# Attention and FP4 feed-forward layer on one core: head buffers prepared and loaded during projection, FFN weights turned in the last head group, another order of loads and maxima

## The chip, the cores and the metric

The kernel runs on one core of one Trainium2 chip. The metric is the device time of one launch in microseconds (us), the median of several runs. Every time below comes from those runs or from one profiled execution.

## The reference

Input x is (4, 2048, 256) in f32. Sixteen heads of 16 columns attend in blocks of 64: the first block of queries looks at all keys, every other block at its own block and its two neighbours. Then comes a gated feed-forward part whose inputs and weights are rounded to FP4 in blocks of 16.

```python
q, k, v = (x @ W + b, split into 16 heads, for W in Wq, Wk, Wv)
out0 = softmax(q[block 0] @ k.T * scale) @ v                  # all 2048 keys
outw = softmax(q[block i] @ k[i-1, i, i+1].T * scale) @ v     # 192 keys
x = layernorm(x + concat(out0, outw) @ Wo + bo)
h = silu(fp4(x) @ fp4(w_gate).T) * (fp4(x) @ fp4(w_up).T)     # 704 columns
x = layernorm(x + fp4(h) @ fp4(w_down).T)
```

## The kernel before

Three functions run one after the other: `project`, `attend`, `finish`. Each is one block of instruction streams, one stream for each engine, and a block ends when all its streams and its DMAs have ended. All DMAs are issued by SyncE (SP), in the order of its code, on one queue. Nearly all products are made as three f32r products of a high and a low part.

`project` goes over 16 tiles of 512 tokens. For each it loads x (512 KB), transposes it on TensorE, makes queries, keys and values, and stores high and low parts of queries and keys to `parts` in HBM (4 x 512 KB) and the values to `v_scr` (2 x 272 KB). SP's step s issues the load of tile s and then the stores of tile s-2. In steps 2 to 7 VectorE and GpSimd (POOL) round the three FFN weights to FP4 (`scale_weight`, `round_weight`, L250 and L252) and SP stores them in `wq_scr`.

`attend` goes over 32 groups of 2 heads of one batch. There are three sets of buffers (`q_in`, `qs`, `ks`, `vals`), and a group g uses set g % 3. Before their first use they are zeroed (`zero_buffer`, L463), and six extra rows in each head are filled with marks that mask other blocks. POOL builds these marks in `prob` (L558), and SP copies them with small DMAs (L471 to L475). A group is loaded with 6 DMAs for queries (L485, 128 KB each, 16 partitions), 6 for keys (L493) and 2 for values (L500, L501). POOL copies `q_in` to `qs` in another order (`spread`, L588).

A group needs two passes over its scores. The first takes the maxima: 20 units of TensorE (`max_unit`, L615 and L619), each reduced on VectorE (`take_max`, L818, L826). The maxima are joined, turned by TensorE (`turn_maxima`, L701), split into a high and a low part on VectorE (`split_maxima`, L836, L838), and four small DMAs (`maxima`, L509) write them as rows into `qs`. Only then can the second pass start: ten units (`exp_unit`, L630), each followed by an Exp on ScalarE (L785), and products with the values (L647), turned and normalised one group later (`turn_values`, L694; `normalise`, L844, L847; `store`, L513).

The passes overlap. While group g is in its second pass, TensorE works in a fixed order on units 8 to 19 of the maxima of g+1 and then on units 0 to 7 of g+2 (`EARLY` is 8). The max units alternate between two PSUM banks, so unit v waits for the reduction of unit v-2. Two places of that order matter here. TensorE's:

```python
max_over_next(0, 2)          # group g+2
if ahead >= 1:
    turn_maxima(g + 1, nbuf)
exp_unit(g, buf, 6)
```

and SP's order in one group: `load_k(g + 2)`, `store(g - 1, 0)`, `load_v(g + 2)`, `store(g - 1, 1)`, `load_q(g + 3)`, `maxima(g + 1)`.

`finish` first has a block of its own (L970 to L984): it loads `Wo` (256 KB), its bias `bob` and the three rounded weights (768, 768 and 704 KB), and turns the rounded weights in 12 steps. A step has up to four transposes on TensorE, one high part on ScalarE and one low part on VectorE. A second block goes over 64 tiles of 128 tokens with the output projection, the norms, the rounding and the FFN. The change leaves that second block as it is but for a few presets.

Of the kernel before, what the change touches and what calls it, by code (L numbers as in the profile page):

```python
# [15 lines left out]

# [35 lines left out]

Q_PART = (0, 1, 0)
K_PART = (0, 0, 1)

# [64 lines left out]
def project(nc, x, wq, bq, wk, bk, wv, bv, w_gate, w_up, w_down, parts, v_scr, wq_scr):  # L120
# [7 lines left out]
    with ExitStack() as ctx:  # L128
# [3 lines left out]
        ident = sb("ident", [P, P], F32)  # L132
# [8 lines left out]
        part_hi, part_lo = sb("part_hi", [P, 2, QK, TOK], F32R), sb("part_lo", [P, 2, QK, TOK], F32R)  # L141
        v_out = sb("v_out", [P, 2, HG, SUB, GH * VC], F32)
        raw = [sb(f"raw_{n}", [P, W_COLS[w]], F32) for w, n in enumerate("gud")]
        rounded = [sb(f"rounded_{n}", [P, W_COLS[w]], F32) for w, n in enumerate("gud")]
# [6 lines left out]
        ident_ready = sem("ident_ready")  # L151
# [16 lines left out]
        PEEL = 10  # L168
        wblocks = lambda a: a.rearrange("p (b q) -> p b q", q=QB)
# [7 lines left out]
        def _(sp):  # L177
# [18 lines left out]
            def store_weight(w):  # L196
                sp.wait_ge(scaled, w + 1)
                sp.dma_start(wq_scr[:, W_AT[w]:W_AT[w] + W_COLS[w]], rounded[w][:]).then_inc(w_stored, 16)
# [32 lines left out]
            run_steps(sp, TILES, 2, step, peel=PEEL)  # L231
# [5 lines left out]
        def _(pool):  # L237
# [3 lines left out]
            for i in range(2):  # L241
                pool.wait_ge(v_ones, 1)
                pool.memset(raw[i][FL:P, (FC - 1) * D:], 0.0).then_inc(zeroed, 1)
                pool.wait_ge(zeroed, i + 1)

            def round_weight(w):

                n, m = rounded[w][:], magics[w % 2][:, 0:W_COLS[w]]
# [6 lines left out]
            def step(at):  # L255
                if (t := at(0)) and isinstance(t.n, int) and t.n - 2 in WEIGHT_AT:
                    round_weight(WEIGHT_AT.index(t.n - 2))
            run_steps(pool, TILES, 1, step, peel=PEEL)

# [57 lines left out]
        def _(dve):  # L317
# [6 lines left out]
            def scale_weight(w, half_):  # L324
# [3 lines left out]
                n, m = rounded[w][:], magics[w % 2][:, 0:cols]  # L328
# [48 lines left out]
def attend(nc, parts, v_scr, attn_scr):  # L377
# [10 lines left out]
    BUFS = 3  # L388
    EARLY = 8
    M_AT = len(Q_PART) * DH  # L390
    MARK_AT = M_AT + 2
    MARKS = 4
    HROWS = P // GH
    UNSEEN = -2.0 ** 100
    with ExitStack() as ctx:
# [3 lines left out]
        ident = sb("ident", [P, P], F32)  # L399
        q_in = [sb(f"q_in{i}", [P, N], F32) for i in range(BUFS)]  # L400
        qs = [sb(f"qs{i}", [P, NBLK, GH, BLK], F32R) for i in range(BUFS)]
        ks = [sb(f"ks{i}", [P, N + 2 * BLK], F32R) for i in range(BUFS)]
        vals = [sb(f"vals{i}", [P, PAIRS + 1, GH, VC], F32) for i in range(BUFS)]
# [12 lines left out]
        ident_ready, o_zeroed = sem("ident_ready"), sem("o_zeroed")  # L416
        patterns = sem("patterns")
        buf_zeroed = [sem(f"buf_zeroed{i}") for i in range(BUFS)]
        marked = [sem(f"marked{i}") for i in range(BUFS)]
        q_loaded = [sem(f"q_loaded{i}") for i in range(BUFS)]  # L420
        k_loaded = [sem(f"k_loaded{i}") for i in range(BUFS)]
        q_spread = sem("q_spread")
        v_in = [sem(f"v_in{i}") for i in range(BUFS)]
# [5 lines left out]
        QK_LOADS = GH * len(Q_PART)  # L429
        V_LOADS, M_LOADS, MARK_LOADS = 2, GH * 2, GH * 3  # L430
        SPLITS, ZEROED, PATTERNS = 3, 4, 7
        block = ctx.enter_context(nc.Block())


        flat = prob[:].rearrange("p u n -> p (u n)")
        ones, k_marks, q_marks = flat[0:2, 0:N], flat[0:MARKS, N:2 * N], flat[0:MARKS, 2 * N:3 * N]

        blocks = prob[:].rearrange("p u (b j i) -> p u b j i", j=GH, i=BLK)
        qk_g = parts.rearrange("s t b c (h r) n -> s t (b c h) r n", r=GROWS)
# [18 lines left out]
        def zero_buffer(eng, i):  # L458

            for n, dst in enumerate((q_in[i][:], ks[i][:].bitcast(F32), vals[i][:], qs[i][:].bitcast(F32))):  # L460
                if n:
                    eng.wait_ge(buf_zeroed[i], n)
# [911 lines left out]
```

## Time and profile before

| | us |
|---|---|
| median of 3 runs (lowest, highest) | 1423.29 (1419.87, 1439.92) |
| the profiled execution | 1428.59 |
| its span, first to last instruction | 1426.6 |
| `project` | 0 to 190 |
| `attend`, of which before its first exponential unit | 191.9 to 862, 57 |
| weight block of `finish` | 864.3 to 881.0 |
| tiles of `finish` | 881.0 to 1426.6 |

The limits differ by stage, so busy shares of the whole span say little, and each stage is read by itself. In a row of the timeline, the square brackets hold the time for which the engine had been idle before, and what ended the wait. "PEclk" is the granted clock of TensorE, where 1.00 is 2.4 GHz and 0.50 is 1.2 GHz.

### The profile page before, as it was taken

How to read it: one execution, taken by the hardware profiler on the slowest of the kernel's cores; microseconds unless marked ns; L12 is line 12 of the kernel's file. 1: busy time of each engine (PE TensorE's matmuls, PEld its weight loads, DVE VectorE, ACT ScalarE, POOL GpSimd, SP SyncE). 2: the span in 40 equal slices, each digit the busy share in tenths (PEclk: the TensorE clock that was granted, in tenths of full speed). 3: DMA queues.
4: the chain of work that ended last, by engine and by line, in shares of the span. 5: the costliest groups of instructions: out<-in, count | busy, mean ns of one | idle time of the engine just before them, and what ended most of it. 6: DMA issues, size and time to landing. Idle time of an engine off the chain costs nothing. (4 is left out here: it accounts for less than half of the span.)

```text
span 1426.6 us, 34817 instructions
## 1 busy us (share of the span) xinstructions
PE 1292.7 (91%) x11332; PEld 1079.8 (76%) x11332; DVE 1036.1 (73%) x2081; ACT 751.8 (53%) x1134; POOL 602.2 (42%) x704
## 2 busy tenths in 40 slices
PE   6988915999999999999999994799999999999997
PEld 6877813877777777777777763689999989999986
DVE  4964554656666666656666633799999999999996
ACT  3333300545555555555555562566666666666664
POOL 0220053112222112222122201698888888888875
PEclk9999955999999999999999996799999999999999
DMA  8998967556767666667566604323222222222200
GB/s 264 302 322 270 327 140 118 93 106 115 115 115 117 113 105 109 111 107 117 101 117 115 104 18 109 80 54 76 60 75 60 74 60 71 64 70 64 71 27 30
DMA packets 182649, 162.87 MB, mean 114 GB/s; under 512 B 86668, under 2 KB 154892, under 8 KB 176396
## 3 DMA queue, kind: packets, MB, share of 16 engines
q1 hardware_dynamic: 182600, 162.24, 51.7%
q8 instruction: 28, 0.46, 0.1%
q14 instruction: 21, 0.17, 0.1%
HBM read 90.18 MB, written 61.54 MB: 106 GB/s over the span
## 5 line engine op out<-in xcount | busy, mean ns | idle before, releaser
L785 ACT ACTIVATE at_prob<-at_exp_ps 128x1024 f32<-128x1024 f32 x320 | 310.7, 1022 | 270.7 <-PE at_exp_ps L630 270.5
L818 DVE TENSOR_REDUCE at_mx<-at_max_ps 128x2 f32<-128x384 f32 x480 | 249.7, 553 | 182.0 <-PE at_max_ps L615 181.8
L588 POOL CAST at_qs<-at_q_in 64x2048 fp32r<-64x2048 f32 x64 | 121.1, 1892 | 476.2 <-DMA at_q_in<-parts 435.5
L630 PE MATMUL at_exp_ps<-at_qs,at_ks 128*128 128x128 f32 (+2 forms) x1056 | 214.2, 342 | 22.2 <-DMA at_qs<-at_m_lo 22.1
L615 PE MATMUL at_max_ps<-at_ks,at_qs 128*128 128x192 f32 (+1 forms) x992 | 184.5, 296 | 46.5 <-POOL at_qs L588 44.1
L615 PEld LDWEIGHTS at_max_ps<-at_ks,at_qs 128*128 128x128 f32 x992 | 153.4, 199 | 94.4 <-issue 62.3
L647 PE MATMUL at_o_ps<-at_prob,at_vals 128*17 128x64 f32 (+3 forms) x4608 | 203.1, 290 | 0.0
L630 PEld LDWEIGHTS at_exp_ps<-at_qs,at_ks 128*128 128x128 f32 x1056 | 153.0, 197 | 42.9 <-issue 28.5
L647 PEld LDWEIGHTS at_o_ps<-at_prob,at_vals 128*17 128x17 f32 x4608 | 124.2, 99 | 50.4 <-issue 22.9
L1098 PE MATMUL fi_gu_ps<-fi_wgu_hi,fi_ax_hi 128*128 128x512 f32 (+1 forms) x384 | 145.1, 378 | 1.8 <-DVE fi_h L1281 1.8
L1099 PE MATMUL fi_gu_ps<-fi_wgu_hi,fi_ax_lo 128*128 128x512 f32 (+1 forms) x384 | 145.0, 378 | 0.0
L1100 PE MATMUL fi_gu_ps<-fi_wgu_lo,fi_ax_hi 128*128 128x512 f32 (+1 forms) x384 | 144.7, 377 | 0.0
L1202 ACT ACTIVATE fi_hs<-fi_hn 128x704 f32<-128x704 f32 x64 | 50.8, 794 | 171.0 <-DVE fi_hn L1303 171.0
L1230 POOL TENSOR_TENSOR fi_hd<-fi_hc,fi_hd 128x704 f32<-128x704 bf16 x64 | 99.2, 1550 | 51.2 <-DVE fi_hd L1277 51.2
L826 DVE TENSOR_REDUCE at_mx<-at_max_ps 128x1 f32<-128x512 f32 x128 | 88.2, 689 | 36.1 <-PE at_max_ps L619 33.2
L1098 PE MATMUL fi_wd_ps<-fi_wd_hi,fi_hT_hi 128*128 128x256 f32 x384 | 109.6, 285 | 1.5 <-DVE fi_res L1319 0.9
L1100 PE MATMUL fi_wd_ps<-fi_wd_lo,fi_hT_hi 128*128 128x256 f32 x384 | 108.8, 283 | 0.0
L1099 PE MATMUL fi_wd_ps<-fi_wd_hi,fi_hT_lo 128*128 128x256 f32 x384 | 108.6, 283 | 0.0
L1233 POOL TENSOR_TENSOR fi_hq<-fi_hd,fi_h_max 128x704 f32<-128x704 f32 x64 | 89.1, 1391 | 9.0
L1098 PEld LDWEIGHTS fi_gu_ps<-fi_wgu_hi,fi_ax_hi 128*128 128x128 f32 x384 | 73.2, 191 | 13.2 <-issue 2.0
L1100 PEld LDWEIGHTS fi_gu_ps<-fi_wgu_lo,fi_ax_hi 128*128 128x128 f32 x384 | 72.9, 190 | 10.8
L1099 PEld LDWEIGHTS fi_gu_ps<-fi_wgu_hi,fi_ax_lo 128*128 128x128 f32 x384 | 72.8, 190 | 10.6
(150 smaller groups left out, 2752.9 us busy)
## 6 DMA issues: line engine op xcount, KB each, us to landing
at_q_in<-parts SPq DMA_DIRECT2D x192, 128.0 KB, 4.6
at_ks<-parts SPq DMA_DIRECT2D x192, 128.0 KB, 4.5
parts<-pr_part_hi SPq DMA_DIRECT2D x32, 512.0 KB, 4.6
parts<-pr_part_lo SPq DMA_DIRECT2D x32, 512.0 KB, 6.2
v_scr<-pr_v_out SPq DMA_DIRECT2D x32, 272.0 KB, 6.9
at_vals<-v_scr SPq DMA_DIRECT2D x64, 136.0 KB, 2.7
fi_x_kept<-fi_x SPq DMA_DIRECT2D x64, 136.0 KB, 2.0
pr_x_in<-in_L_attn_x_dram SPq DMA_DIRECT2D x16, 512.0 KB, 7.1
```

What stands on the lines that cost most here:

```text
L588: pool.tensor_copy(qs[buf][rows, :, j], q_in[buf][rows].rearrange("p (b i) -> p b i", i=BLK)).then_inc(q_spread, 1)
L615: last = pe.matmul(out[:, i * WIN:i * WIN + n], q[:, qb].rearrange("p j i -> p (j i)"), k[:, qb * BLK:qb * BLK + n], start=True, stop=True)
L630: return pe.matmul(exp_ps[u % 2][:, at:at + n * P], k[:, t * P:(t + 1) * P], q[:, first:first + n].rearrange("p b j i -> p (b j i)"), star ...
L647: return pe.matmul(o_ps[quad:quad + VC, dst * BLK:(dst + src.stop - src.start) * BLK], vals[buf][:, t, j], blocks[:, u, src, j], start=fir ...
L785: act.activation(prob[:, u], exp_ps[u % 2][:], ACT.Exp, scale=SCALE).then_inc(exp_done, 1)
L818: dve.tensor_reduce(mx[buf][:, 2 * w + 1:2 * w + 3], max_ps[v % 2][:, 0:2 * WIN].rearrange("p (i k) -> p i k", i=2), AX.X, ALU.max).then_i ...
L826: dve.tensor_reduce(mx[buf][:, at:at + 1], max_ps[v % 2][:], AX.X, ALU.max).then_inc(max_taken, 1)
L1098: pe.matmul(dst, lh, rh, start=first, stop=False)
L1099: pe.matmul(dst, ll, rh, start=False, stop=False)
L1100: return pe.matmul(dst, lh, rl, start=False, stop=last_)
L1230: pool.tensor_tensor(hd[:, t.odd], hc[:, t.odd], hd[:, t.odd], ALU.subtract).then_inc(hg_done, 1)
L1233: pool.tensor_tensor(blocks(hq[:, t.odd, 0:FF]), blocks(hd[:, t.odd]), each_of_block(h_max[:, t.odd]), ALU.mult).then_inc(hq_done, 1)
```

## The change

- Two of the three buffer sets are now made before `project` and live through it. `project`'s POOL zeroes and marks set 0 before the FFN weights and set 1 after them (`preset_buffer`), each in 4 memsets and 2 x 7 small steps, without the marks' DMAs. Set 2 is zeroed in `attend`, and ScalarE copies the marks into it.
- In step 12 of `project`, SP loads group 0 (14 DMAs), and POOL spreads its queries at the end of `project`. `part_hi` and `part_lo` lie in the memory that later holds the FFN weights, and the FP4 rounding works in place. Both serve to make room.
- At the head of `attend`, SP loads group 1, writes the maxima of group 0, and then loads the queries of group 2.
- In each group `load_q(g + 3)` comes right behind `load_k(g + 2)`.
- `turn_maxima` comes ahead of `max_over_next(0, 2)` on TensorE, and `split_maxima` ahead of `take_over_next(0, 2)` on VectorE.
- The weight block of `finish` is gone. In the last group, SP loads the rounded weights and `Wo` into the three `q_in` as soon as all queries are spread. The 12 turning steps take the places of the 12 max units 8 to 19 on TensorE and VectorE. ScalarE makes their high parts between its Exps.
- `bob` is loaded at the head of the second block, whose POOL waits for it.

```diff
+def zero_buffer(pool, heads, i):
+    for n, dst in enumerate((heads.q_in[i][:], heads.vals[i][:], heads.ks[i][:].bitcast(F32),
+                             heads.qs[i][:].bitcast(F32))):
+        if n:
+            pool.wait_ge(heads.preset[i], n)
+        pool.memset(dst, 0.0).then_inc(heads.preset[i], 1)
...
+def preset_buffer(pool, heads, i):
...
+    zero_buffer(pool, heads, i)
+    for j in range(GH):
...
+        mark(rows, 0, UNSEEN).then_inc(done, 1)
...
+        mark(rows, MARKS, UNSEEN).then_inc(done, 1)
...
+        pool.tensor_copy(k[at:at + EXTRA, BLK:BLK + N], rows).then_inc(done, 1)
...
+        pool.memset(k[at:at + 2, BLK:BLK + N].bitcast(F32), 1.0).then_inc(done, 1)
...
+        pool.memset(rows, 0.0).then_inc(done, 1)
...
+        mark(rows, 2, 1.0).then_inc(done, 1)
...
+        pool.memset(q[at:at + EXTRA, 0:BLK], 0.0).then_inc(done, 1)
...
+                if (t := at(0)) and isinstance(t.n, int) and t.n == LOAD_AT:
+                    load_first()
+
+            def load_first():
+                for i in range(2):
+                    sp.wait_ge(stored[i], 16 * STORES * PER // 2)
+                sp.wait_ge(heads.preset[0], BUF_PRESETS)
+                load_queries(sp, heads, parts, 0, 0)
+                load_keys(sp, heads, parts, 0, 0)
+                load_values(sp, heads, v_scr, 0, 0)
...
+            preset_buffer(pool, heads, 0)
...
+            for w in range(3):
+                round_weight(w)
+            preset_buffer(pool, heads, 1)
+            spread_queries(pool, heads, 0, 0, 0)
...
-            for g in range(2):
-                load_q(g, g)
-                load_k(g, g)
-                mark(g)
-                load_v(g, g)
-            sp.wait_ge(buf_zeroed[2], ZEROED)
-            mark(2)
+            load_q(1, 1)
+            load_k(1, 1)
+            load_v(1, 1)
+            maxima(0, 0)
             load_q(2, 2)
-            maxima(0, 0)
...
                 if loads:
                     load_k(g + 2, (buf + 2) % BUFS)
+                if more:
+                    load_q(g + 3, buf)
+                if not has_next:
+                    load_weights()
                 if has_prev:
                     store(g - 1, 0)
...
-                if more:
-                    load_q(g + 3, buf)
...
+            def load_weights():
+                sp.wait_ge(q_spread, GROUPS * GH)
+                for w in range(3):
+                    sp.dma_start(wq4[w], wq_scr[:, W_AT[w]:W_AT[w] + W_COLS[w]]).then_inc(w_loaded[w], 16)
+                sp.dma_start(wo_raw, wo.rearrange("(c p) n -> p c n", p=P)).then_inc(wo_in, 16)
...
+            zero_buffer(pool, heads, BUFS - 1)
+            pool.wait_ge(preset[BUFS - 1], ZEROED)
+            spread_queries(pool, heads, 1, 1, 0)
...
+            def turn_weights(n):
+                src, cols, rows, hi, lo = turns[n]
+                if n == 0:
+                    pe.wait_ge(max_taken, GROUPS * MAXES)
+                pe.wait_ge(w_loaded[src], 16)
+                wait(pe, w_lo_done, n - 1)
+                for k, col in enumerate(cols):
+                    last = pe.transpose(max_ps[n % 2][0:rows, k * P:(k + 1) * P], wq4[src][:, col:col + rows], ident[:])
+                last.then_inc(turned, 1)
...
                         if ahead >= 1:
                             max_unit(g + 1, nbuf, nturn, v)
+                        elif v - EARLY < len(turns):
+                            turn_weights(v - EARLY)
...
-                max_over_next(0, 2)
                 if ahead >= 1:
                     turn_maxima(g + 1, nbuf)
+                max_over_next(0, 2)
                 exp_unit(g, buf, 6)
...
             def body(g, buf, turn, has_prev, ahead):
+                if not ahead:
+                    weights_hi(0, 2)
                 exponentiate(g, 0)
                 exponentiate(g, 1)
+                if not ahead:
+                    weights_hi(2, 4)
...
-                take_over_next(0, 2)
...
                 if ahead >= 1:
                     split_maxima(g + 1)
-                take_over_next(2, 8)
+                take_over_next(0, 8)
```

## Rows read from the trace of the kernel before

**Rows 1.** The page: TensorE's busy time, and its granted clock in 40 slices.
```profile
PE 1292.7 (91%) x11332; PEld 1079.8 (76%) x11332; DVE 1036.1 (73%) x2081; ACT 751.8 (53%) x1134; POOL 602.2 (42%) x704
...
PEclk9999955999999999999999996799999999999999
```
**Rows 2.** Windows: stretch, its length, busy of each engine (instructions), PEclk, DMA share, GB/s.
```profile
100.00:180.00 80.00, 72.20 (x406) 62.56 (x405) 40.43 (x66) 27.32 (x38) 0.00 (x0) 0.96 0.95 297
...
202.00:214.00 12.00, 0.00 (x0) 0.00 (x0) 8.13 (x5) 0.00 (x0) 10.55 (x8) 0.50 0.97 134
```
**Rows 3.** Waits in 100 to 180 us: engine, line, releaser, total, times, longest.
```profile
PE pr_xT_ps L270 <- DMA pr_x_in<-in_L_attn_x_dram: 7.8, 4, 3.5
```
**Rows 4.** Lines by form, POOL, 190 to 250 us: busy, mean ns, idle before.
```profile
L558 POOL TENSOR_SCALAR_AFFINE_SELECT at_prob<-at_prob 4x2048 f32<-4x2048 f32 x3 | 6.4, 2126 | 0.4
L463 POOL MEMSET at_qs<- 128x4096 f32 x1 | 3.5, 3511 | 0.1
```
**Rows 5.** Timeline, POOL, projection: start, length, instruction, idle before.
```profile
47.78 3.52 POOL L250 TENSOR_TENSOR pr_rounded_g<-pr_magics,pr_rounded_g 128x1536 f32<-128x1536 f32 x1 [43.60 <-DVE pr_rounded_g L349]
```
**Rows 6.** Timeline from the start of attention to its first exponential unit.
```profile
191.87 1.79 POOL L562 MEMSET at_prob<- 2x2048 f32 x1 [95.24 <-POOLq L128]
...
224.53 1.14 PE L615 MATMUL at_max_ps<-at_ks,at_qs 128*128 128x192 f32 x4 [42.18 <-POOL at_qs L588]
...
242.02 1.17 PE L615 MATMUL at_max_ps<-at_ks,at_qs 128*128 128x192 f32 x4 [1.90 <-POOL at_qs L588]
...
248.86 3.51 PE L630 MATMUL at_exp_ps<-at_qs,at_ks 128*128 128x128 f32 x16
```
**Rows 7.** Windows: 28 whole groups together, then two single ones.
```profile
267.67:808.23 540.56, 519.15 (x6189) 401.24 (x6188) 346.76 (x758) 301.95 (x337) 105.87 (x57) 0.97 0.67 112
577.58:595.56 17.98, 17.98 (x222) 14.04 (x222) 11.28 (x27) 10.64 (x12) 3.06 (x3) 1.00 0.60 105
692.20:714.17 21.97, 21.32 (x222) 15.91 (x222) 12.13 (x27) 10.88 (x12) 3.33 (x3) 0.84 0.54 92
```
**Rows 8.** Timeline of one group's maxima, from turning them to their first use.
```profile
798.33 2.92 SPq L485 DMA_DIRECT2D at_q_in<-parts  x6
...
801.17 0.27 PE L701 MATMUL at_t_ps<-at_ident,at_mx 128*32 128x128 f32 x1
...
802.08 0.27 DVE L836 TENSOR_SCALAR at_m_hi<-at_t_ps 32x128 fp32r<-32x128 f32 x1
...
804.59 0.59 SPq L509 DMA_DIRECT2D at_qs<-at_m_lo  x1
...
805.39 3.12 SPq L493 DMA_DIRECT2D at_ks<-parts  x6
...
806.61 3.84 POOL L588 CAST at_qs<-at_q_in 64x2048 fp32r<-64x2048 f32 x2 [14.63 <-DMA at_q_in<-parts]
...
808.23 2.00 PE L630 MATMUL at_exp_ps<-at_qs,at_ks 128*128 128x128 f32 x16 [0.88 <-DMA at_qs<-at_m_lo]
```
**Rows 9.** Waits in 290 to 825 us, the row of the second pass.
```profile
PE at_exp_ps L630 <- DMA at_qs<-at_m_lo: 19.6, 25, 1.2
```
**Rows 10.** Maxima's DMAs, issue to landing: 290 to 825 us; then 840 to 843.
```profile
DMA to landing us min/median/max: 1.9/3.5/4.1
...
DMA to landing us min/median/max: 1.8/1.8/1.8
```
**Rows 11.** Timeline, last issue of maxima and first exponential unit of the last group.
```profile
840.68 0.59 SPq L509 DMA_DIRECT2D at_qs<-at_m_lo  x1
...
842.57 2.00 PE L630 MATMUL at_exp_ps<-at_qs,at_ks 128*128 128x128 f32 x16 [0.81 <-DMA at_qs<-at_m_lo]
```
**Rows 12.** DMA issues in 770 to 890 us: count, KB each, median us to landing.
```profile
wt_wq_g<-wq_scr SPq DMA_DIRECT2D x1, 768.0 KB, 6.8
```
**Rows 13.** Windows of the weight block: all of it, and 2 us of its loads.
```profile
864.29:881.01 16.72, 7.05 (x36) 6.07 (x36) 6.46 (x13) 5.50 (x13) 1.31 (x7) 0.60 0.51 161
...
872.00:874.00 2.00, 1.85 (x9) 1.88 (x10) 0.10 (x1) 0.73 (x2) 0.00 (x0) 0.50 1.01 421
```

More of the change, by code:

```diff
@@ L15 @@
 from contextlib import ExitStack
+from dataclasses import dataclass
 import concourse.bass as bass
@@ new lines, in spread_queries, with load_queries @@
+def spread_queries(pool, heads, g, buf, turn):
+    pool.wait_ge(heads.q_loaded[buf], (turn + 1) * 16 * QK_LOADS)
+    wait(pool, heads.q_spread, g * GH)
+    for j in range(GH):
+        rows = slice(j * HROWS, (j + 1) * HROWS)
+        pool.tensor_copy(heads.qs[buf][rows, :, j], heads.q_in[buf][rows].rearrange("p (b i) -> p b i", i=BLK)
+                         ).then_inc(heads.q_spread, 1)
+def load_queries(sp, heads, parts, g, buf):
+    rows = parts[:, 0].rearrange("s b c (h r) n -> s (b c h) r n", r=GROWS)
+    for j in range(GH):
+        for part, at in zip(Q_PART, PART_AT):
+            sp.dma_start(heads.q_in[buf][j * HROWS + at:j * HROWS + at + DH], rows[part, g, j * DH:(j + 1) * DH]
+                         ).then_inc(heads.q_loaded[buf], 16)
@@ new lines, in load_keys, with load_values @@
+def load_keys(sp, heads, parts, g, buf):
+    rows = parts[:, 1].rearrange("s b c (h r) n -> s (b c h) r n", r=GROWS)
+    for j in range(GH):
+        for part, at in zip(K_PART, PART_AT):
+            sp.dma_start(heads.ks[buf][j * HROWS + at:j * HROWS + at + DH, BLK:BLK + N].bitcast(F32),
+                         rows[part, g, j * DH:(j + 1) * DH]).then_inc(heads.k_loaded[buf], 16)
+def load_values(sp, heads, v_scr, g, buf):
+    v_g = v_scr[g // HG, g % HG]
+    out = heads.vals[buf][:].rearrange("p t j r -> p t (j r)")
+    sp.dma_start(out[BLK:P, 0:PAIRS], v_g[BLK:P, 0:PAIRS]).then_inc(heads.v_in[buf], 16)
+    sp.dma_start(out[0:BLK, 1:PAIRS + 1], v_g[0:BLK, 1:PAIRS + 1]).then_inc(heads.v_in[buf], 16)
@@ L398, in attend @@
         sem = lambda n: ctx.enter_context(nc.semaphore("at_" + n))
[L399 to L403, printed above, removed]
+        for kept, more in zip((heads.q_in, heads.qs, heads.ks, heads.vals), head_buffer(ctx, nc, BUFS - 1)):
+            kept.append(more)
+        ident, q_in, qs, ks, vals = heads.ident, heads.q_in, heads.qs, heads.ks, heads.vals
         prob = sb("prob", [P, UNITS, 1024], F32)
@@ L575, in _ @@
-            pool.wait_ge(patterns, 7)
-            make_identity(pool, ident, ident_ready)
-            pool.wait_ge(ident_ready, 2)
-            zero_buffer(pool, 2)
-            pool.wait_ge(buf_zeroed[2], ZEROED)
-            def spread(g, buf, turn):
-                pool.wait_ge(q_loaded[buf], (turn + 1) * 16 * QK_LOADS)
-                wait(pool, exp_full, (g - BUFS + 1) * UNITS)
-                wait(pool, q_spread, g * GH)
-                for j in range(GH):
-                    rows = slice(j * HROWS, (j + 1) * HROWS)
-                    pool.tensor_copy(qs[buf][rows, :, j], q_in[buf][rows].rearrange("p (b i) -> p b i", i=BLK)
-                                     ).then_inc(q_spread, 1)
@@ L884, in _, with finish @@
             normalise(GROUPS - 1, 1)
-def finish(nc, x, wo, bo, wq_scr, attn_scr, out):
+def finish(nc, x, bo, attn_scr, out, heads, weights):
     TILES = B * N // P
```

311 lines of the change are left out of this document (145 added, 166 removed).

## Prediction

> **What bounds the kernel now.** I read the page first. TensorE is busy 91% of the span, and its clock is low in two places only, slices 6 and 7 and slices 25 and 26 [rows 1]. These hold the two passages between stages: 178 to 250 us and 856 to 927 us, each slice being 35.7 us. So the kernel has three long stages, each with its own limit, and two passages where TensorE does little.
>
> The windows give each stage's limit. In the projection the DMA engines are busy 95% of the time and move 297 GB/s [rows 2], and TensorE waits for x four times, 7.8 us in 80 [rows 3]. That stage is bound by its transfers, with TensorE close behind. At the start of attention, nothing is computed for 32.7 us (191.87 to 224.53) while buffers are made and loaded, and the first exponential unit starts only at 248.86, 57.0 us after the stage began [rows 6]. In the groups, TensorE is the bound: with no wait a group takes 17.98 us at full clock [rows 7]. But 28 groups together take 540.56 us, 19.31 each, at a mean clock of 0.97. The waits name one part of the difference: the first exponential unit waits for the maxima's rows 25 times, 19.6 us in all [rows 9]. The clock is the other part. The group from 692.20 took 21.97 us at 0.84 with the same 222 matmuls [rows 7], and such slow groups begin at a wait of this kind. The weight block, last, takes 16.7 us in which TensorE does 36 transposes [rows 13].
>
> **The change, part by part.**
>
> Making the buffers. It moves to POOL in the projection. A buffer costs 4 memsets of at most 3.51 us and 14 small steps. The dearest step is the 2.13 us of the marking instruction [rows 4], so a buffer takes at most 43.8 us. With the narrower memsets and copies at their widths I take 33. POOL was idle for 43.6 us before its first rounding at 47.78 [rows 5], and it has nothing to do after the third rounding. Queued behind the waiting POOL is only the rounding, whose SP stores come tiles later. Price 0; without the cover the first rounding would come a few us late, still ahead of its store.
>
> Loading group 0 in the projection. 6 DMAs for queries and 6 for keys are 1.57 MB. At the start of attention such loads moved 134 GB/s with the engines busy 97% [rows 2], so they take 12.0 us, and the values' 0.27 MB about 1.3 more. They are issued before x of tile 13, and the DMA engines are the bound of that stage, so x comes some 13 us later and TensorE stands still. It resumes at the low clock, at which 16 matmuls took 3.51 us [rows 6] and not 2.00 [rows 8], for a few us: 1 more. The projection ends 14 us later. The bounds are 5, if these loads overlap the stores well, and 20, if the clock stays down for two tiles.
>
> (The Trainium skill, "SBUF — State Buffer", section on the DMA port swizzle, gives a load into 16 partitions four ports of 27.2 GB/s, so 109 GB/s. The trace shows 134, as two heads' loads reach different partitions. By the page the 12.0 us would be 14.4, and the result 2.4 us later.)
>
> From the start of attention to the first exponential unit. The first max unit can go at once, as group 0's queries are spread. From 224.53 to the end of turning is 15.6 us, and from 242.02 to 248.86 the eight early units of group 1 take 6.8 [rows 6]. Their wait of 1.90 for the spread falls away, since group 1 loads during the first pass. Sum 22.7 with the first latency, where there were 57.0: 34.3 less. The maxima's rows are issued after some 16 us and need under 5, so they don't come later. Less the 14 of the projection this leaves 20. The loads of groups 2 and 3 now stand close behind each other ahead of the second maxima's rows, for which I take off 2: **18 us gained**, between 8 and 30.
>
> The groups. Turning the maxima two max units sooner brings the split from 802.08 [rows 8] to about 801.0, 1.1 us sooner. The max units that follow wait for takes delayed by 0.6 us, just about when TensorE gets to them: at most 0.2. The moved loads matter more. Now the queries are issued at 798.33 and land when the spread starts, at 806.61. The maxima's rows, issued behind them until 805.2, are used at 808.23 [rows 8]. They land 3.5 us after issue in the median, and 1.8 on the empty queue at 840 [rows 10]. After the change the queries go out at about 790. Keys and queries together take 12 to 14 us from 787, then come 0.5 MB of values and outputs (2 to 4 us), so the queue is empty about when the rows are issued. They gain 1.1 by their issue and up to 1.7 by the queue, against a mean wait of 0.78 (19.6 / 25). So the wait goes, and with it most of the clock's falls. I take 18.1 us for a group, the 17.98 of one without a wait and 0.1 for the takes. 28 x (19.31 - 18.1) = **34 us gained**. The upper bound is 28 x 1.33 = 37. The lower is 10, if another wait of half the size takes its place and keeps the falls of the clock. The queries need to be spread 12 us after the start of the next group, so being sooner there is worth nothing.
>
> The weights. The 16.7 us of the block go [rows 13]; `bob` at the head of the next block gives 1.4 back, so 15.3. But the work comes back in the last group, at its head. Turning step 0 stands before the first exponential unit, and its load is issued only behind the last maxima's row, at 841.3 [rows 11]. That load took 6.8 us with others ahead of it [rows 12]. Alone it should take the 1.8 of a small one and 0.79 MB at 421 GB/s [rows 13], 3.7; I take 4.0 and it is there at 845.7. Six transposes at the low clock (7.05 us for 36) are 1.2, so the first exponential unit moves from 842.57 to 846.9: 4.3 later. The pause costs clock, 1.5. ScalarE's 13 steps, 5.50 us, fall into a group that TensorE and ScalarE go through in turn, so I count them whole. 15.3 - 4.3 - 1.5 - 5.5 = **4 us gained**, between -2 and 10.
>
> Sum: 18 + 34 + 4 = 56. The profiled span of 1426.6 becomes 1370.6, and with the 2.0 outside it (1428.59) 1372.6. The median was 5.3 below the profiled run. Part of that will be falls of the clock, which the change removes anyway, so I take off half: **1370 us**.
>
> **The rivals.** A: as above, 1370.
>
> B: the wait changes its cause. The rows now stand behind keys, queries, values and one output, 2.1 MB. For it speaks that the groups' DMA share is already 0.67 [rows 7] and the two loads run at 134 GB/s at best. Against it, the share leaves a third of each group free. The groups then gain 10 in place of 34: 1394.
>
> C: the projection pays more, some 26 us in place of 14, since x of two tiles is late and the clock falls for both. For it: TensorE waits for x already [rows 3]. Against: after the burst the queue is empty. 1382.
>
> D: the last group pays 12 us more, as the turning steps on two PSUM banks serialise TensorE, ScalarE and VectorE (7.05, 5.50 and 6.46 us [rows 13]), and the weights change from gain to loss: 1382.
>
> E: slower than before. The same queue as B, but not drained when the rows are issued, in every group. TensorE then pauses over 1 us in each, and each is like the one of 21.97 us at clock 0.84. The groups lose 28 x (21.97 - 19.31) = 74 us and the rest gains 22: 1370 + 34 + 74 = 1478. It turns to a loss from a group of 20.1 us on. (The Trainium skill, "DMA: Bandwidth & Descriptors", on HWDGE ordering, says that each DMA engine takes descriptors in ring order, so the rows can't pass the loads. Rows used right after the queries landed agree.) Against it: the bytes of a group are the same as before.
>
> **Chances.** A 0.58, B 0.17, C 0.12, D 0.08, E 0.05. About 2% is what a measurement of this kernel can tell from no change, which puts the line at 1394.8. A, C and D are under it, and B lies on it; I give a third of B to faster. So faster 0.83, same 0.12, slower 0.05. The range takes A with the ends of its terms, C, D and most of B: 1352 to 1398.
>
> **What would show it.** The projection's last instruction near 204, with one pause of TensorE of 10 us or more at about 145. The first exponential unit 22 to 24 us after attention starts. Groups of 18.1 us at clock 1.00, and no row of waits for `m_lo` above 3 us in all. TensorE idle for about 4 us ahead of the first transposes of the weights. No weight block. The prediction is wrong if groups stay above 18.6 us, or if the projection ends after 212.

## The result, and the profile after

| | before | after |
|---|---|---|
| median of 4 runs each (lowest, highest), us | 1422.24 (1419.87, 1439.92) | 1376.48 (1370.48, 1377.42) |
| ratio after / before, 95% interval | | 0.9643 (0.9561 to 0.9726) |
| the profiled execution, its span | 1428.59, 1426.6 | 1370.48, 1368.4 |

The kernel is faster by 3.6%. A ratio here is one of means, and leaves out executions more than 1.5% above the fastest of the same kernel; it need not be the ratio of the medians. The profiled execution of the changed kernel is the fastest of its four, 6.0 us below its median, and that of the kernel before lies 6.4 above its median. So the spans differ by 58.2 us, and the medians by 45.8. The ledger below is one of spans.

The page first. The two dips of the clock are still there. The first, in slices 5 to 7, is shallower and wider: 8, 8 and 6, where before had 5 and 5 in slices 6 and 7 [rows 1]. It now begins in the projection. The second is one slice long, where it was two.

```profile
PE 1282.7 (94%) x11332; PEld 1070.0 (78%) x11332; DVE 1022.2 (75%) x2073; ACT 758.5 (55%) x1138; POOL 653.6 (48%) x729
...
PEclk9999886999999999999999996999999999999999
```

Then the timeline around the first passage (start, length, instruction, and in brackets the idle time before it with what ended it). Its rows answer to [rows 6].

```profile
133.95 4.62 SPq L214 DMA_DIRECT2D at_q_in<-parts  x6
...
142.61 0.59 SPq L318 DMA_DIRECT2D pr_x_in<-in_L_attn_x_dram  x1
...
150.73 1.96 PE L397 MATMUL pr_xT_ps<-ident,pr_x_in 128*128 128x128 f32 x8 [9.75 <-DMA pr_x_in<-in_L_attn_x_dram]
...
199.29 1.14 PE L686 MATMUL at_max_ps<-at_ks,at_qs 128*128 128x192 f32 x4 [9.21 <-PEq L243]
...
221.55 3.51 PE L701 MATMUL at_exp_ps<-at_qs,at_ks 128*128 128x128 f32 x16
...
243.95 2.04 PE L701 MATMUL at_exp_ps<-at_qs,at_ks 128*128 128x128 f32 x16 [1.88 <-DMA at_qs<-at_m_lo]
```

SP issues group 0's loads from 133.95 on, and x of the next tile is issued only at 142.61. TensorE then stands still for 9.75 us. Attention starts at 199.0, where before it started at 191.87. Its first max unit goes at once, and the first exponential unit (16 matmuls) starts at 221.55, where before it started at 248.86. The first unit of group 1 still waits 1.88 us for the maxima's rows.

The windows (length, then busy of PE, PEld, DVE, ACT and POOL, PEclk, DMA share, GB/s) of the same 28 groups as in [rows 7], of one of them, of group 0, and of group 30 come next.

```profile
243.95:753.79 509.84, 509.84 (x6189) 395.47 (x6189) 345.65 (x755) 301.21 (x336) 104.07 (x56) 1.00 0.84 118
517.78:535.92 18.14, 18.14 (x222) 14.10 (x221) 12.37 (x28) 10.76 (x13) 3.79 (x3) 1.00 0.84 118
221.55:243.95 22.40, 20.30 (x175) 16.56 (x173) 12.14 (x25) 10.29 (x11) 7.44 (x4) 0.76 0.95 121
771.95:793.08 21.13, 16.73 (x210) 12.44 (x209) 8.19 (x19) 10.96 (x14) 0.00 (x0) 0.97 0.27 96
```

28 groups take 509.84 us where they took 540.56. TensorE has no idle time in them, and its clock rounds to 1.00; the first of them, behind the wait of 1.88, took 19.76 us at 0.91. The transfers are the same, but the DMA engines now show as busy for 0.84 of the time and not 0.67: queries and keys are in flight together, and each transfer lasts longer (a load of queries takes 8.1 us from issue to landing in the median between 290 and 740 us, and took 4.4). The timeline of the last group answers to [rows 11].

```profile
786.77 0.50 SPq L612 DMA_DIRECT2D at_qs<-at_m_lo  x1
...
787.33 1.51 SPq L603 DMA_DIRECT2D at_q_in<-wq_scr  x3
...
791.92 1.51 PE L781 MATMUL at_max_ps<-ident,at_q_in 128*128 128x128 f32 x6 [4.40 <-DMA at_q_in<-wq_scr]
...
793.08 3.65 PE L701 MATMUL at_exp_ps<-at_qs,at_ks 128*128 128x128 f32 x16
...
822.20 0.35 SPq L1112 DMA_DIRECT2D fi_bob<-in_L_attn_bo_dram  x1
```

The last of the maxima's rows is issued from 786.77 to 787.27, and the weights right behind it. TensorE waits 4.40 us for them, and goes on at half the clock: 3.65 us for 16 matmuls that take 1.90 at full clock.

| stretch | before | after | gained |
|---|---|---|---|
| start to the first exponential unit of group 0 | 248.86 | 221.55 | 27.3 |
| from there to that of group 1 | 18.81 | 22.40 | -3.6 |
| from there over 28 groups | 540.56 | 509.84 | 30.7 |
| from there to that of group 31 | 34.34 | 39.29 | -5.0 |
| from there to the end | 584.03 | 575.32 | 8.7 |
| span | 1426.6 | 1368.4 | 58.2 |

So the first passage gave 23.7, the groups 30.7 and the weights 3.8. Predicted were 18, 34 and 4.

The first figure is the least certain. `e4_weights_early`, below, has the same code up to group 30. In its profiled execution attention starts at 204.7, the first exponential unit of group 0 at 227.26 and that of group 1 at 250.88, where here they are 199.0, 221.55 and 243.95. By it the first passage gave 16.8.

### The profile page after: what moved, and what is told of

Its sections match the earlier page's. It is cut to its first block and busy times, and to the rows that moved or that the text cites. A ratio compares the mean times of both kernels' runs of the same rounds, so it can differ in the third digit from the quotient of the medians.

```text
span 1368.4 us, 34733 instructions
## 1 busy us (share of the span) xinstructions
PE 1282.7 (94%) x11332; PEld 1070.0 (78%) x11332; DVE 1022.2 (75%) x2073; ACT 758.5 (55%) x1138; POOL 653.6 (48%) x729
## 5 line engine op out<-in xcount | busy, mean ns | idle before, releaser
L701 PE MATMUL at_exp_ps<-at_qs,at_ks 128*128 128x128 f32 (+2 forms) x1056 | 208.0, 336 | 1.9 <-DMA at_qs<-at_m_lo 1.9
L718 PE MATMUL at_o_ps<-at_prob,at_vals 128*17 128x64 f32 (+3 forms) x4608 | 199.8, 286 | 0.0
L686 PE MATMUL at_max_ps<-at_ks,at_qs 128*128 128x192 f32 (+1 forms) x992 | 188.5, 297 | 11.6 <-PEq L243 9.2
L1137 PE MATMUL fi_gu_ps<-wide,fi_ax_hi 128*128 128x512 f32 (+1 forms) x384 | 144.9, 377 | 1.8 <-DVE fi_h L1323 1.8
L1138 PE MATMUL fi_gu_ps<-wide,fi_ax_lo 128*128 128x512 f32 (+1 forms) x384 | 144.6, 377 | 0.0
L1139 PE MATMUL fi_gu_ps<-wide,fi_ax_hi 128*128 128x512 f32 (+1 forms) x384 | 144.4, 376 | 0.0
L1137 PE MATMUL fi_wd_ps<-wide,fi_hT_hi 128*128 128x256 f32 x384 | 108.8, 283 | 1.6 <-DVE fi_res L1361 0.9
L1138 PE MATMUL fi_wd_ps<-wide,fi_hT_lo 128*128 128x256 f32 x384 | 108.0, 281 | 0.0
L1139 PE MATMUL fi_wd_ps<-wide,fi_hT_hi 128*128 128x256 f32 x384 | 107.9, 281 | 0.0
L1137 PEld LDWEIGHTS fi_gu_ps<-wide,fi_ax_hi 128*128 128x128 f32 x384 | 72.3, 188 | 14.0 <-issue 2.0
L1138 PEld LDWEIGHTS fi_gu_ps<-wide,fi_ax_lo 128*128 128x128 f32 x384 | 72.2, 188 | 11.9
L1139 PEld LDWEIGHTS fi_gu_ps<-wide,fi_ax_hi 128*128 128x128 f32 x384 | 72.2, 188 | 11.8
```

The source lines that it names most:

```text
L686: last = pe.matmul(out[:, i * WIN:i * WIN + n], q[:, qb].rearrange("p j i -> p (j i)"), k[:, qb * BLK:qb * BLK + n], start=True, stop=True)
L701: return pe.matmul(exp_ps[u % 2][:, at:at + n * P], k[:, t * P:(t + 1) * P], q[:, first:first + n].rearrange("p b j i -> p (b j i)"), star ...
L718: return pe.matmul(o_ps[quad:quad + VC, dst * BLK:(dst + src.stop - src.start) * BLK], vals[buf][:, t, j], blocks[:, u, src, j], start=fir ...
L1137: pe.matmul(dst, lh, rh, start=first, stop=False)
L1138: pe.matmul(dst, ll, rh, start=False, stop=False)
L1139: return pe.matmul(dst, lh, rl, start=False, stop=last_)
```

## The experiments

The ledger tells where the time came from, but not which edit brought it. Twelve kernels were run for that. Ratios are against the kernel before, measured again on the same chip. Its median was 1422.2 to 1428.2 in the four sets of runs, so a few us between kernels of different sets mean little.

**1. The order of turning, undone.** `e1_turn_back` is the changed kernel in which the maxima are turned and split late again.

```diff
+                max_over_next(0, 2)
                 if ahead >= 1:
                     turn_maxima(g + 1, nbuf)
-                max_over_next(0, 2)
...
+                take_over_next(0, 2)
                 if ahead >= 1:
                     split_maxima(g + 1)
-                take_over_next(0, 8)
+                take_over_next(2, 8)
```

> The changed kernel with turn_maxima and split_maxima put back behind the two max units and their takes; all else as changed. Theory Q (the moved queries alone remove the wait, turning sooner only delays two takes): groups of 17.95 to 18.0 us in place of 18.15, no wait for m_lo in the groups, 28 x 0.17 = 5 us faster than the changed kernel, near 1370. Theory T (both are needed, since the queue is emptied only just in time): the wait comes back with 0.3 to 0.8 us a group, groups of 18.4 to 18.8 and 8 to 18 us slower, 1384 to 1394.

Measured: 1370.22 (1368.44 to 1373.68), ratio 0.958 (0.952 to 0.964). The timeline of one group of the changed kernel, from its first exponential unit to the next group's:

```profile
517.78 1.90 PE L701 MATMUL at_exp_ps<-at_qs,at_ks 128*128 128x128 f32 x16
...
529.06 0.28 PE L772 MATMUL at_t_ps<-ident,at_mx 128*32 128x128 f32 x1
529.30 0.69 PE L686 MATMUL at_max_ps<-at_ks,at_qs 128*128 128x192 f32 x4
529.82 1.11 PE L701 MATMUL at_exp_ps<-at_qs,at_ks 128*128 128x512 f32 x4
...
535.92 1.34 PE L701 MATMUL at_exp_ps<-at_qs,at_ks 128*128 128x128 f32 x11
```

The same of `e1_turn_back`:

```profile
521.53 1.90 PE L701 MATMUL at_exp_ps<-at_qs,at_ks 128*128 128x128 f32 x16
...
532.82 0.69 PE L686 MATMUL at_max_ps<-at_ks,at_qs 128*128 128x192 f32 x4
533.35 0.27 PE L772 MATMUL at_t_ps<-ident,at_mx 128*32 128x128 f32 x1
533.37 1.17 PE L701 MATMUL at_exp_ps<-at_qs,at_ks 128*128 128x512 f32 x4
...
539.37 0.89 PE L701 MATMUL at_exp_ps<-at_qs,at_ks 128*128 128x128 f32 x7
```

A group takes 18.14 us with the early turn and 17.84 with the late one. The exponential unit behind the turn starts 12.04 us into the group in the one (529.82 - 517.78) and 11.84 in the other (533.37 - 521.53), which is 0.2 of the 0.3. In 28 such groups that would make 8.4 us. The 28 groups of the two profiled executions differ by 5.2 (509.84 and 504.68), as group 1 took 22.14 us in `e1_turn_back` and 19.76 in the changed kernel. It brings nothing in return there, since no group needed the rows sooner: in `e1_turn_back` TensorE waits for them 0.3 us in all between 290 and 740 us. At group 1 the unit waits 3.91 us in `e1_turn_back` and 1.88 in the changed kernel. That is no sign that the early turn helps there: `e4_weights_early`, `e5_load_late` and `e7_two_groups` turn early too, and wait 3.03, 3.97 and 3.38. The medians differ by 6.3 us in the same direction; as the intervals of the ratios overlap, it is the length of the groups that shows it.

**2. The queries moved back.** In `e2_queries_back` SP loads the queries last again, as before the change. In `e3_both_back` the turn is late again too.

```diff
-                if more:
-                    load_q(g + 3, buf)
...
+                if more:
+                    load_q(g + 3, buf)
                 if has_next:
                     maxima(g + 1, (buf + 1) % BUFS)
```

> The changed kernel with load_q(g + 3) put back behind the second store; maxima are still turned sooner. Theory Q: the maxima's rows still land behind the queries at the old time of about 1 us after them, so the wait of 0.5 to 0.8 us stays with its falls of the clock, and groups take 18.9 to 19.3 us; 20 to 30 us slower than the changed kernel, 1396 to 1406. Theory T (the 1.1 us of turning sooner cover the mean wait of 0.78): groups of 18.2 to 18.5, 1378 to 1386.

> The changed kernel with both orders of the groups put back. Both theories: groups of 19.2 to 19.4 us as before, 30 us slower than the changed kernel, near 1406. It gives what the passages alone are worth: before less 16 to 18 us. If it is less than 20 us slower than the changed kernel, the slow groups of before were no property of the orders.

Measured: 1479.05 (1464.9 to 1492.61), ratio 1.032 (1.023 to 1.040), and 1502.33 (1496.61 to 1509.67), ratio 1.051 (1.043 to 1.059). Both are slower than the kernel before, which no theory had expected. The waits of `e3_both_back` between 290 and 740 us, the landing of the maxima's DMAs there, the window, and a row of its timeline:

```profile
PE at_exp_ps L701 <- DMA at_qs<-at_m_lo: 39.4, 20, 2.9
...
DMA to landing us min/median/max: 3.0/4.6/5.5
...
290.00:740.00 450.00, 410.58 (x4401) 313.76 (x4397) 246.12 (x537) 214.94 (x239) 75.62 (x40) 0.88 0.61 95
...
518.25 3.15 PE L701 MATMUL at_exp_ps<-at_qs,at_ks 128*128 128x128 f32 x16 [1.76 <-DMA at_qs<-at_m_lo]
```

Every group now waits about 2 us (39.4 / 20) for the rows and goes on at the low clock: 3.15 us for the 16 matmuls. A group has 222 matmuls, so it takes 450 x 222 / 4401 = 22.7 us. `e3_both_back` has before's two orders, and yet the rows land 4.6 us after their issue, where before they landed after 3.5 [rows 10]. Some other part of the change must load the queue. `e2_queries_back` is 23 us faster than `e3_both_back` by the medians, so with rows this late the early turn brings something. Its profiled execution, 1492.61, is the slowest of its four and 13.6 above its median, so its trace shows only part of that: a span of 1490.5 against 1501.3, and 32.3 us of the same wait in 20 times where `e3_both_back` has 39.4.

**3. The queries moved, alone.** `e6_before_queries` is the kernel before with `load_q(g + 3)` right behind `load_k(g + 2)` and nothing else.

```diff
                     load_k(g + 2, (buf + 2) % BUFS)
+                if more:
+                    load_q(g + 3, buf)
...
-                if more:
-                    load_q(g + 3, buf)
```

> The kernel before with load_q(g + 3) right behind load_k(g + 2), and nothing else. Theory Q: groups of 18.0 us at clock 1.00, 28 x 1.3 = 36 us faster than before, about 1386, over half of the gain of the whole change by one moved call. Theory T: half of the wait stays, groups of 18.5 to 18.8, 14 to 22 us faster, 1400 to 1408.

Measured: 1385.54 (1385.32 to 1388.37), ratio 0.969 (0.963 to 0.976). The landing of the maxima's DMAs, and the window:

```profile
DMA to landing us min/median/max: 1.8/1.8/2.3
...
290.00:740.00 450.00, 450.00 (x5589) 353.77 (x5579) 310.69 (x681) 271.66 (x303) 94.78 (x50) 1.00 0.81 121
```

The rows land after 1.8 us, as on an empty queue [rows 10]. TensorE never stops, and a group takes 450 x 222 / 5589 = 17.9 us (17.83 from one first exponential unit to the next). This one move of two lines brings about as much as the whole change: 42.7 us by the medians, against 45.8.

**4. What the new orders hide: the rows of the buffers.** The diff ahead of the prediction shows parts of the change only, and neither it nor the list above it has this one. A head's three loads of 16 partitions went to partitions 0, 16 and 32 of its 64. They now go to 0, 16 and 48, and the maxima's rows lie at 32. `e8_before_rows` is the kernel before with that layout alone.

```diff
-    M_AT = len(Q_PART) * DH
+    M_AT = 32
+    PART_AT = (0, 16, 48)
...
-                        at = j * HROWS + s * DH
+                        at = j * HROWS + PART_AT[s]
```

> The kernel before with the row layout of the changed one and nothing else: parts of a head at rows 0, 16 and 48 in place of 0, 16 and 32, the maxima's rows and marks from 32 on. What is computed and moved is the same. Theory L (the layout sets how fast the loads land: the second and third load of a head now go to partitions that by the Trainium skill, SBUF - State Buffer, on the DMA port swizzle, lie on the same ports): the rows of the maxima land 0.8 to 1.2 us later, the wait is 1.5 to 2.2 us a group with a fall of the clock in most groups, 1490 to 1510. Theory O (something else in the changed kernel, such as SP's later issue, made the run with both orders put back slow): within 10 us of before.

Measured: 1517.27 (1511.43 to 1524.9), ratio 1.061 (1.052 to 1.070). Waits between 290 and 740 us, landing, and window:

```profile
PE at_exp_ps L631 <- DMA at_qs<-at_m_lo: 39.7, 21, 3.2
...
DMA to landing us min/median/max: 3.4/4.5/5.0
...
290.00:740.00 450.00, 412.34 (x4432) 315.29 (x4432) 248.24 (x540) 217.22 (x241) 77.57 (x41) 0.88 0.62 96
```

This is `e3_both_back` again: the same wait, the same landing, groups of 450 x 222 / 4432 = 22.5 us. So the layout alone costs about 90 us in the old order of loads. The price is paid through the rows: they land 1 us later, the wait passes from some 0.8 us a group to 1.9, and the clock falls in each.

`e9_interleaved` asks whether it is the neighbourhood of the loads that matters. It is `e3_both_back` with the loads issued in turn between the two heads, so that two that follow each other lie 64 partitions apart.

```diff
-    for j in range(GH):
-        for part, at in zip(Q_PART, PART_AT):
+    for part, at in zip(Q_PART, PART_AT):
+        for j in range(GH):
```

> The changed kernel with both orders put back, as in e3, but the 6 loads of queries and of keys issued in turn between the two heads (part outside, head inside), so that no two neighbours in the queue go to the same ports. Theory L: the wait of about 2 us a group falls to 0.8 or less, 1400 to 1415 in place of 1502. Theory O, or the layout slows the loads by something else than neighbours on the same ports: 1490 to 1510 as e3.

Measured: 1428.82 (1411.17 to 1440.26), ratio 0.996 (0.991 to 1.001). Waits and landing:

```profile
PE at_exp_ps L701 <- DMA at_qs<-at_m_lo: 21.7, 22, 1.6
...
DMA to landing us min/median/max: 2.4/3.7/4.7
```

The layout is the same, that of the maxima's rows too, and 73 us are back by the order of issue alone. So it is the loads that matter, and not where the rows lie. They show it themselves: a load of queries lands 4.7 us after its issue in `e3_both_back` and 4.8 in `e8_before_rows`, and after 4.4 in the kernel before and 4.3 in `e9_interleaved` (medians, 290 to 740 us). In the layout (0, 16, 48) two loads of a head that follow each other, those at 16 and at 48, seem to be slow together; they are not when a load of the other head stands between them. It is not all: 1400 to 1415 us were expected, and a group takes 20.0 us on average over 28 groups, where before it took 19.3. The Trainium skill, "SBUF — State Buffer", on the DMA port swizzle, offers a cause: a partition and the one 32 above it use the same port, and the one 64 above uses another. By that, 16 to 31 and 48 to 63 share four ports, while the old sequence 0, 16, 32 changes ports at every load. That fits the 73 us and the slower loads, but no run here measured a port by itself, so it is argued and not shown.

`e12_before_interleaved` makes the same edit in the kernel before, where neighbours already differ.

> The kernel before with its loads issued in turn between the heads, and nothing else. In its layout no two neighbours of a head's loads share ports anyway. If neighbours alone matter: within 8 us of before. If it matters too that the loads go in turn to both halves of the partitions, so that more of the ports work at once: the rows land sooner, the wait of 0.78 us goes, and it is 20 to 40 us faster.

Measured: 1422.17 (1410.88 to 1434.1), ratio 0.997 (0.993 to 1.000). No gain that can be told from none. Going in turn to the two halves of the partitions brings nothing by itself, so it is no other reason for the 73 us.

**5. The load of group 0 in the projection.** `e5_load_late` still prepares the buffers there, but loads group 0 at the head of attention.

```diff
-                load_queries(sp, heads, parts, 0, 0)
-                load_keys(sp, heads, parts, 0, 0)
-                load_values(sp, heads, v_scr, 0, 0)
...
+            load_q(0, 0)
+            load_k(0, 0)
+            load_v(0, 0)
             load_q(1, 1)
```

> The changed kernel with group 0 loaded and spread at the head of attention, and the buffers still prepared in the projection. Theory of the prediction (the load costs in the projection nearly what it saves at the head of attention): the projection ends 8 to 13 us sooner, near 190, the first max unit comes 13 us after the start of attention in place of 0.3, POOL's two spreads and the queue of two groups' loads add a few us; 2 to 8 us slower than the changed kernel, 1379 to 1385. Rival (the early load is the main gain of the first passage): 12 to 20 us slower.

Measured: 1375.52 (1374.3 to 1380.17), ratio 0.964 (0.960 to 0.969). Its timeline:

```profile
201.96 1.14 PE L686 MATMUL at_max_ps<-at_ks,at_qs 128*128 128x192 f32 x4 [24.22 <-DMA at_ks<-parts]
...
224.25 3.51 PE L701 MATMUL at_exp_ps<-at_qs,at_ks 128*128 128x128 f32 x16
...
247.43 3.68 PE L701 MATMUL at_exp_ps<-at_qs,at_ks 128*128 128x128 f32 x16 [3.97 <-DMA at_qs<-at_m_lo]
```

Attention starts at 186.9, some 12 us sooner than in the changed kernel, and TensorE then waits for the keys. The first exponential unit comes 2.7 us later than in the changed kernel, within what that point moves between kernels (221.2 to 227.3 us). The time is the same, where 2 to 8 us more were expected. So the early load is worth nothing: its bytes cost as much in a stage bound by transfers as they did at the head of attention. The gain of the passage is the making of the buffers.

This run also gives the price of the load in the projection. The profiled executions of the five kernels that load group 0 there head by head (the changed kernel, `e1_turn_back`, `e2_queries_back`, `e3_both_back` and `e4_weights_early`) start attention at 199.0 to 204.7, 202.7 on average. Without the load it is 186.9, and 188.0 to 191.9 (189.9 on average) in the four kernels with before's projection. So the load costs 13 to 16 us.

`e7_two_groups` goes the other way and loads group 1 in the projection as well.

```diff
+                if (t := at(0)) and isinstance(t.n, int) and t.n == LOAD_AT + 1:
+                    load_second()
...
-            load_q(1, 1)
-            load_k(1, 1)
-            load_v(1, 1)
             maxima(0, 0)
```

> The changed kernel with group 1 loaded in the projection too, one step after group 0, and no longer at the head of attention. It doubles what is moved into the projection. Theory of the prediction (the projection is bound by transfers, so each group's load makes it longer by its 13 us): its end moves from 198 to 211, attention's head gains nothing, 10 to 14 us slower than the changed kernel. Rival (there is slack, as only 7 of 14 us showed for the first group): end at 205, 5 to 8 us slower. What comes after gains up to 3 us where the maxima of group 1 no longer wait behind the loads of groups 2 and 3.

Measured: 1384.54 (1381.63 to 1386.23), ratio 0.968 (0.961 to 0.976). Its timeline:

```profile
210.54 1.14 PE L691 MATMUL at_max_ps<-at_ks,at_qs 128*128 128x192 f32 x4 [9.13 <-PEq L243]
...
232.80 3.51 PE L706 MATMUL at_exp_ps<-at_qs,at_ks 128*128 128x128 f32 x16
```

The first max unit stands 11.3 us later than in the changed kernel, and so does the first exponential unit; against `e4_weights_early`, measured in the same set of runs, it is 5.5. The median is 8 us above the changed kernel's, but as the intervals of the ratios overlap (0.961 to 0.976 and 0.956 to 0.973), what it costs is known only as 5 to 12 us. Whether the second group costs the projection its full 13 us isn't settled. It gains nothing: the wait at group 1 is 3.38 us, as in the other kernels.

**6. The weights one group earlier.** `e4_weights_early` is the changed kernel with the weights loaded in group 30.

```diff
-                if not has_next:
+                if isinstance(g, int) and g == GROUPS - 2:
                     load_weights()
```

> The changed kernel with the loads of the FFN weights issued in group 30 in place of group 31; all else as changed. The theory of the prediction (TensorE waits at the head of the last group for the first weights, and its clock falls): the wait of 4.4 us and 2 us of half clock go, the first exponential unit of the last group comes 5 us sooner and the whole is 6 to 8 us faster, 1368 to 1371. Rival (the last group is bound by the turning steps passed between three engines, and the wait only overlaps it): 0 to 3 us, 1374 to 1377.

Measured: 1368.44 (1361.09 to 1374.22), ratio 0.956 (0.948 to 0.963). The window of group 30, which answers to the last window of the changed kernel above, and two rows of the timeline:

```profile
780.37:796.53 16.16, 16.16 (x210) 11.89 (x209) 8.20 (x19) 10.47 (x13) 0.00 (x0) 1.00 0.37 141
...
795.88 0.88 PE L781 MATMUL at_max_ps<-ident,at_q_in 128*128 128x128 f32 x6
796.53 2.00 PE L701 MATMUL at_exp_ps<-at_qs,at_ks 128*128 128x128 f32 x16
```

The wait is gone and the 16 matmuls are back at full clock. Group 30 takes 16.16 us and not 21.13. The last group is 2.7 us shorter too: from its first exponential unit to `bob` it is 26.4 us, and was 29.1 (822.20 - 793.08). That is 7.7 us, and the medians differ by 8.0. So the wait did not merely overlap the turning steps.

**7. The best together.** `e10_best` is the changed kernel with the edits of `e1_turn_back`, `e4_weights_early` and the alternating loads. `e11_best_first` adds to it that group 3's queries are loaded behind the maxima in group 0.

> The changed kernel with three edits of the runs before together: maxima turned late as in e1, weights loaded in group 30 as in e4, the loads issued in turn between the heads as in e9. Groups of 17.85 us in place of 18.15 (8 us), the last group 7 us shorter, and faster loads, so that the wait at group 1 shrinks and the projection pays less: 1356 to 1362. If the three overlap, 1364 to 1368.

> As e10, and in group 0 alone the queries of group 3 are loaded behind the maxima of group 1. Theory (the wait of 2 to 4 us at group 1 is the queue of the loads ahead of the maxima's rows): the wait goes, with its fall of the clock, 2 to 5 us faster than e10. Rival (the queue is full by groups 1 and 2 anyway): no difference.

Measured: 1354.9 (1353.36 to 1356.22), ratio 0.950 (0.945 to 0.954), and 1356.26 (1354.76 to 1361.24), ratio 0.951 (0.947 to 0.956). Timeline of `e10_best`, start of groups 0 and 1:

```profile
221.24 3.51 PE L701 MATMUL at_exp_ps<-at_qs,at_ks 128*128 128x128 f32 x16
...
241.84 3.02 PE L701 MATMUL at_exp_ps<-at_qs,at_ks 128*128 128x128 f32 x16 [1.58 <-DMA at_qs<-at_m_lo]
```

Timeline of `e11_best_first`, start of groups 0, 1 and 2:

```profile
221.69 3.51 PE L704 MATMUL at_exp_ps<-at_qs,at_ks 128*128 128x128 f32 x16
...
241.83 1.90 PE L704 MATMUL at_exp_ps<-at_qs,at_ks 128*128 128x128 f32 x16
...
263.59 1.90 PE L704 MATMUL at_exp_ps<-at_qs,at_ks 128*128 128x128 f32 x16
```

The last wait of this kind is taken away in `e11_best_first`, and the clock is full again at 241.83. But group 1 then takes 21.76 us, and 21.19 in `e10_best`, so nothing is gained. Its trace shows why:

```profile
255.53 0.66 PE L689 MATMUL at_max_ps<-at_ks,at_qs 128*128 128x192 f32 x4 [2.34 <-issue]
```

TensorE stands for 2.34 us ahead of the first max unit of group 3, which by the code needs that group's keys. Their six loads are issued from 242.76 on, right behind the six late ones of its queries, and the last is issued at about 245.1 and lands 10.4 us later, at 255.5. Then the clock falls, to 0.57 between 256 and 260 us. The wait has moved from the rows of group 1 to the keys of group 3.

`e10_best` is 21.6 us faster than the changed kernel and the fastest of all.

## Why the prediction was right, and where it was not

The time was 1376.48 against a forecast of 1370, inside the range of 1352 to 1398, and the case was A. The three sums stood at 18, 34 and 4, and came out at 23.7, 30.7 and 3.8. Step by step:

- **What bounds each stage.** Right. A transfer added to the projection cost time there (`e7_two_groups`), and in the groups TensorE was the bound once the wait was gone.
- **Making the buffers, price 0.** Right. `e5_load_late` has this part without the load and has the whole gain of the passage.
- **Loading group 0 in the projection, 14 us.** The size was about right. The pause was 9.75 us where 10 or more were foretold, and 11.7 to 13.3 in the four experiments with the same load. The stage ended 7 us later than before in the profiled executions, but that of the changed kernel was a short one: on average over five kernels it ended 13 us later (16 against `e5_load_late`). Within the term, 1.57 MB at 134 GB/s are 11.7 us and not 12.0.
- **Start of attention to the first exponential unit, 22.7 us.** It took 22.55. But the prediction put the gain down to the two edits together, and only one earns it: without the early load the sum is the same.
- **The step that was too small in the passage** is "for which I take off 2", the loads ahead of the second maxima's rows. Group 0 lost 3.6: the wait of 1.88 us, and a clock of 0.76 over the group. In `e4_weights_early` it lost 4.8, with a wait of 3.03.
- **The groups, 34 us.** The mechanism was right, and shown by `e6_before_queries` alone: rows that land after 1.8 us, no wait, clock 1.00. The predicted 18.1 us a group was 18.14 for the groups in the middle; the first of the 28 took 19.76, so that the mean was 18.21. That the 18.1 came so close is luck in part: the 17.98 taken for a group at full clock is 17.83 in `e6_before_queries`, and the 0.1 for the early turn is 0.3.
- **Turning sooner** was said to bring the split 1.1 us sooner and to cost "at most 0.2", with 0.1 taken. That term was mis-sized: it costs 0.3 a group, up to 8.4 us in all, and the 1.1 us were not needed with the queries out of the way.
- **The layout of the rows was priced at nothing, by not being named.** This is the one real error. It costs some 90 us in the old order of loads (`e8_before_rows`). The sum was saved because the moved queries leave the queue empty when the rows are issued, whatever the layout. The two parts don't add: moving the queries is worth about 43 us on the kernel before and 132 on the changed one (1502.33 - 1370.22, with the late turn in both).
- **The weights, 4 us.** 3.8 by the profile. The first exponential unit of the last group was foretold 4.3 us later. It starts 5.8 after the last row's issue ends (787.27 to 793.08) and 1.3 before (841.27 to 842.57), which is 4.5 later; its own terms, 841.3 + 4.0 + 1.2, would make 846.5 and not 846.9. From there to the start of the next block it is 29.1 us where it was 21.7, 7.4 more for the 1.5 and 5.5 foretold. Seven to eight more us lay in the place of the load (`e4_weights_early`).
- **The rivals.** B, C and D did not come: no group behind group 1 waited for its rows, the projection paid 13 to 16 us and not 26, and the last group grew by 7.4 and not by 19. E, given 0.05, did not come either, but its mechanism is real, and the prediction had its numbers: it gave 22 us for a group with a pause of over 1 us and a total of 1478. `e3_both_back` has 22.7 us and 1502. What separates A from E is one move of `load_q`, with the layout as it is.

Three things stay open. One is the cause of the slow loads, for which the ports are only argued. Another is why `e9_interleaved`, with the loads in turn and the buffers made early, is still 20 us slower than the 1406 that its passages and before's groups would give. The third is where all of the 23 us between `e2_queries_back` and `e3_both_back` lie, as no trace of an execution near the median of the first was kept.

## What to carry to other kernels

A small transfer on which the busiest engine waits should be issued when its queue is empty: move the bulk loads ahead of it by a few microseconds, and judge by its time from issue to landing, which was 1.8 us alone and 3.5 to 5.6 behind bulk. Look at every part of a change that touches where transfers land, even if it adds no work, and at which loads follow each other. A transfer moved into a stage that is bound by transfers is not hidden; work for an idle engine is.

## What the runs showed of the hardware

- A wait of 1.9 to 2.0 us in each group, where it had been 0.8, makes the group 3 us longer and not 1.1: 22.5 us against 19.3, since the granted clock over the groups falls from 0.97 to 0.88. Groups with no wait at all take 17.8 us with the late turn and 18.15 with the early one.
- Six loads of 128 KB, each into 16 partitions, cost 90 us over the kernel by a shift of one of three by 16 partitions, and 73 of them come back by issuing the loads of the two halves in turn. A load itself lands after 4.7 to 4.8 us and not 4.3 to 4.4. On the small DMA behind them it is 1 us: 4.6 us to its landing and 3.7.
- The DMA share of the groups rose from 0.67 to 0.84 for the same bytes when queries and keys were issued together. The rate rose only from 112 to 118 GB/s, as the shorter groups make it. So the busy share here is no measure of how near a limit the transfers are.
